# Order of work in four stages of a two-layer transformer kernel: quantised feed-forward, token projection, second attention, mixture of experts

**Profile.** The page is one execution under the profiler, slowest core; times in us unless marked ns, Lnnn a source line. Parts: engine busy times, 40 slices in busy tenths (PEclk is TensorE's granted clock), DMA queues, the critical chain, the costliest instruction groups (busy, mean ns, idle before and its releaser), DMA issues. The chain is left out here.

```text
span 5797.9 us, 139949 instructions
## 1 busy us (share of the span) xinstructions
PE 5047.6 (87%) x53862; PEld 3290.6 (57%) x53862; DVE 3899.8 (67%) x6898; ACT 3137.8 (54%) x4796; POOL 2453.7 (42%) x2096
## 2 busy tenths in 40 slices
PE   7788888888798799788889879997889999989994
PEld 3455555555576544477777768885532333346674
DVE  5999999999797855544444434444688888844424
ACT  5899999999655755322222223333435666642222
POOL 1788787888565533344444431113530000001214
PEclk9999999999999999799999999998789999999997
DMA  5202020110211233323333321112652222232256
GB/s 171 54 24 43 17 46 24 33 27 17 65 55 46 72 136 148 150 101 105 105 104 102 105 101 44 55 44 66 151 150 43 46 45 45 43 97 72 76 162 187
DMA packets 442677, 460.53 MB, mean 79 GB/s; under 512 B 228546, under 2 KB 377528, under 8 KB 433840
## 3 DMA queue, kind: packets, MB, share of 16 engines
q1 hardware_dynamic: 419984, 401.14, 24.5%
q0 software_dynamic: 8192, 25.17, 1.2%
q10 hardware_dynamic: 13856, 25.37, 1.2%
HBM read 278.15 MB, written 173.39 MB: 78 GB/s over the span
## 5 line engine op out<-in xcount | busy, mean ns | idle before, releaser
L539 POOL TENSOR_SCALAR attn_u<-attn_rel,attn_aux 128x1024 f32<-128x1024 f32 x512 | 1088.7, 2127 | 258.9 <-DVE attn_nm L568 248.1
L694 PE MATMUL attn_tp<-attn_ident,attn_pr 128*128 128x128 f32 x4096 | 571.1, 283 | 221.3 <-ACT attn_pt L630 219.2
L3426 DVE TENSOR_REDUCE attn_mx<-attn_mp 128x1 f32<-128x512 f32 x1024 | 652.6, 685 | 92.9 <-PE attn_mp L3505 91.9
L694 PEld LDWEIGHTS attn_tp<-attn_ident,attn_pr 128*128 128x128 f32 x4096 | 440.6, 142 | 457.9 <-ACT attn_pt L630 319.2
L560 DVE SCALAR_TENSOR_TENSOR attn_u<-attn_rel,attn_aux,attn_u 128x1024 f32<-128x1024 f32 x512 | 677.6, 1324 | 15.6 <-DVE attn_nm L568 7.3
L3490 ACT ACTIVATE attn_pt<-attn_st 128x1024 f32<-128x1024 f32 x512 | 506.5, 1022 | 284.5 <-PE attn_st L3516 284.0
L654 ACT ACTIVATE attn_pr<-attn_pr,attn_nm 128x1024 f32<-128x1024 f32 x512 | 622.4, 1216 | 51.1 <-DVE attn_nm L568 50.9
L568 DVE CUSTOM_DVE_ANT_0 attn_pr<-attn_u,attn_s 128x1024 f32<-128x1024 f32 x512 | 619.6, 1210 | 23.0 <-DVE attn_u L560 10.6
L630 ACT ACTIVATE attn_pt<-attn_tp 128x512 f32<-128x512 f32 x1024 | 585.7, 661 | 6.0 <-PE attn_tp L694 3.2
L3505 PE MATMUL attn_mp<-attn_kt,attn_qt 96*128 96x512 bf16 x1024 | 371.9, 394 | 18.3 <-DMA attn_qt<-s_q 17.5
L1686 PE MATMUL gin_pw<-gin_w,gin_xt 128*128 128x512 f32 x768 | 343.9, 601 | 3.2 <-ACT gin_qkv L1638 3.2
(11 more groups left out here) (542 smaller groups left out, 10728.1 us busy)
## 6 DMA issues: line engine op xcount, KB each, us to landing
s_qkv<-gin_qkv SPq DMA_DIRECT2D x32, 1536.0 KB, 5.0
core_qk<-s_qkv SPq DMA_DIRECT2D x32, 1024.0 KB, 5.1
attn_qt<-s_q SPq DMA_DIRECT2D x384, 64.0 KB, 3.0
attn_kt<-s_k SPq DMA_DIRECT2D x192, 128.0 KB, 4.6
moe_rows<-s_hid_s SPq DMA_DIRECT2D x78, 256.0 KB, 2.8
core_arow<-s_alr SPq DMA_DIRECT2D x32, 512.0 KB, 3.7
core_grow<-s_gar SPq DMA_DIRECT2D x32, 512.0 KB, 3.6
core_vv<-s_qkv SPq DMA_DIRECT2D x32, 512.0 KB, 3.5
```

Source lines behind the costliest of these rows:

```text
L539: pool.tensor_scalar(u[:, x % 4], rel[:, z % 2, 1], aux[:, s, 4 + NH + h:5 + NH + h], aux[:, s, 4 + 2 * NH + h:5 + 2 * NH + h], ALU.mult, ...
L694: ins = pe.transpose(tp[k][:, n], pr[:, x % BUF, (4 * k + n) * P:(4 * k + n + 1) * P], ident[:])
L3426: dve.reduce_max(mx[w % 2][:].rearrange("p h t a -> p (h t a)")[:, j:j + 1], bank(("row", number))[:], AX.X).then_inc(m["max_done"], 1)
```

**Old kernel.**

| | before |
|---|---|
| median of 3 runs | 5806.1 us (5803.22 to 5812.38) |
| the profiled execution's own time / its span | 5799.72 / 5797.9 us |
| busy TensorE | 5047.6 us (87%) |
| busy VectorE | 3899.8 us (67%) |
| busy ScalarE | 3137.8 us (54%) |
| busy GpSimd | 2453.7 us (42%) |
| mean granted TensorE clock | 0.954 of full speed |

**Task.**

```python
def _L0_ffn_ref(x, w_gate, w_up, w_down):        # stage_ffn0
    def _act_quant(x):
        scale = 127.0 / jnp.clip(jnp.max(jnp.abs(x), axis=-1, keepdims=True), 1e-05)
        xq = jnp.clip(jnp.round(x * scale), -128.0, 127.0) / scale
    ...
    gate = jax.nn.silu(_bitlinear(x, w_gate))
    up = _bitlinear(x, w_up)
    return _bitlinear(gate * up, w_down)

def gated_delta_net(h, Wq, Wk, Wv, Wb, Wa, A_log, dt_bias, Wg, o_norm_w, Wo):   # its inputs: stage_gdn_in
    q = l2norm(jax.nn.silu(h @ Wq).reshape(b, s, H, DK))
    k = l2norm(jax.nn.silu(h @ Wk).reshape(b, s, H, DK))
    v = jax.nn.silu(h @ Wv).reshape(b, s, H, DV)
    beta = jax.nn.sigmoid(h @ Wb)
    g = -jnp.exp(A_log) * jax.nn.softplus(h @ Wa + dt_bias)
    ...

def _L1_ffn_ref(src, ...):
    attn = jnp.einsum('bhqd,bhkd->bhqk', q, k) / np.sqrt(DH)    # stage_attn1
    attn = jax.nn.softmax(attn, axis=-1)
    sa = jnp.einsum('bhqk,bhkd->bhqd', attn, v)
    ...
    x = _rmsnorm(src + sa @ Wo, norm1_w)                       # stage_moe
    shared = _swiglu(flat @ W_shared_in) @ W_shared_out
    topv, topi = jax.lax.top_k(p_expert, TOPK)                 # 2 of 8 experts
    w = jnp.zeros((S, E), flat.dtype).at[jnp.arange(S)[:, None], topi].set(topv)
    h = _swiglu(flat @ W1_shared)
    for e in range(E):
        routed = routed + h @ W2_experts[e] * w[:, e:e + 1]
```

**Modification.**

- `stage_ffn0`: ScalarE rounds the transposed tokens (tile 2) before the transposed hidden values (tile 5); TensorE transposes the tokens before the hidden values and the down product.
- `stage_gdn_in`: the loads of tokens are issued two pairs ahead, the second pair's before the loop. In the last pair the first half of the last gates' series stands between the sum of squares and the wait for its root.
- `stage_attn1`: keys are loaded before the identity; the first queries are loaded from ScalarE's queue. In the slot where a group of sums begins (n == LAG), `weigh` stands behind both pairs of transposed scores, not behind the first.
- `stage_moe`: TensorE's `prefix` goes behind the fourth inner product, VectorE's `places` behind the fourth gating product.

```diff
--- before.py
+++ after.py
@@ -1340,17 +1340,17 @@
                     act.wait_ge(m["g_mm"], t + 1)
                     need(act, "h_done", t - 1)
                     act.activation(two(hg[:, t % 2]), pg[:], ACT.Silu, scale=sx[:, t % 4, 0:1]).then_inc(m["g_c"], 1)
+                t = tile(2)
+                if t is not None:
+                    act.wait_ge(m["xt_mm"], t + 1)
+                    need(act, "u_mm", t - 1)
+                    act.activation(xqt[:, t % 2], px[:], ACT.Identity, bias=rnd[:]).then_inc(m["xt_c"], 1)
                 t = tile(5)
                 if t is not None:
                     act.wait_ge(m["ht_mm"], t + 1)
                     need(act, "out_mm", t - 1)
                     act.activation(hqt[:, t % 2].rearrange("p k n -> p (k n)"), ph[:].rearrange("p a n -> p (a n)"), ACT.Identity, bias=rnd[:]
                                    ).then_inc(m["ht_c"], 1)
-                t = tile(2)
-                if t is not None:
-                    act.wait_ge(m["xt_mm"], t + 1)
-                    need(act, "u_mm", t - 1)
-                    act.activation(xqt[:, t % 2], px[:], ACT.Identity, bias=rnd[:]).then_inc(m["xt_c"], 1)
                 t = tile(4)
                 if t is not None:
                     act.wait_ge(m["hs_done"], t + 1)
@@ -1378,6 +1378,13 @@
                         for k in range(KD):
                             ins = pe.matmul(pu[:, n], xqt[:, t % 2, k], wu[:, k, n * 512:(n + 1) * 512], start=k == 0, stop=k == KD - 1)
                     ins.then_inc(m["u_mm"], 1)
+                t = tile(2)
+                if t is not None:
+                    pe.wait_ge(m["xu_done"], t + 1)
+                    need(pe, "xt_c", t)
+                    for c in range(KD):
+                        ins = pe.transpose(px[:, c], xu[:, t % 2, c * P:(c + 1) * P], ident[:])
+                    ins.then_inc(m["xt_mm"], 1)
                 t = tile(5)
                 if t is not None:
                     pe.wait_ge(m["hu_done"], t + 1)
@@ -1393,13 +1400,6 @@
                     for k in range(KI):
                         ins = pe.matmul(po[:, 0:D], hqt[:, t % 2, k], wd[:, k], start=k == 0, stop=k == KI - 1)
                     ins.then_inc(m["out_mm"], 1)
-                t = tile(2)
-                if t is not None:
-                    pe.wait_ge(m["xu_done"], t + 1)
-                    need(pe, "xt_c", t)
-                    for c in range(KD):
-                        ins = pe.transpose(px[:, c], xu[:, t % 2, c * P:(c + 1) * P], ident[:])
-                    ins.then_inc(m["xt_mm"], 1)
 
 
 GH = 8
@@ -1467,9 +1467,10 @@
                                    (alog[:], d["L1_attn_A_log"].partition_broadcast(P), "gb_in"),
                                    (dtb[:], d["L1_attn_dt_bias"].partition_broadcast(P), "gb_in")):
                 sp.dma_start(dst, src).then_inc(m[name], 16)
+            load(1)
             for p, last in pairs(sp):
-                if not last:
-                    load(p + 1)
+                if not last and not next_to_last(p):
+                    load(p + 2)
                 for z in range(2):
                     for k in (z * NC + NC - 2, z * NC + NC - 1):
                         hold(sp, r.passed, m[f"pw_c{k % 4}"], p * PER + k // 4 + 1)
@@ -1584,6 +1585,8 @@
                     dve.tensor_scalar(nq[:, z], nq[:, z], 1e-6, None, ALU.add).then_inc(e["nq"][z], 1)
                     if z == 0 and not last:
                         first(p + 1)
+                    if last and z:
+                        series(1, gates[1], 0)
                     dve.wait_ge(e["rq"][z], p + 1)
                     link(dve.tensor_scalar(rq[:, z, 0:GH], rq[:, z, 0:GH], DK ** -0.5, None, ALU.mult))
                     v = qkv[:, z, 0:2 * GD].rearrange("p (h e) -> p h e", e=DK)
@@ -1592,8 +1595,7 @@
                     if next_to_last(p):
                         series(0, gates[0], z)
                 link.done()
-            for n in range(2):
-                series(1, gates[1], n)
+            series(1, gates[1], 1)
             dve.wait_ge(m["alr_c"], 1)
             dve.wait_ge(m["zeros"], 1)
             for n in range(2):
@@ -3359,9 +3361,9 @@
                 sp.dma_start(d["at1"][bass.ds(u * S + (w % 2) * W, W), :].rearrange("(t p) c -> p t c", p=P),
                              row[:, w % 2]).then_inc(m[f"out{w % 2}"], 16)
 
+            load_k(sp, 0, 0)
             sp.dma_start(ident[:], d["ident"]).then_inc(m["id_in"], 16)
-            load_k(sp, 0, 0)
-            for w in range(3):
+            for w in range(1, 3):
                 load_q(sp, 0, w)
             load_v(0, 0)
             negated_maxima(0, 0)
@@ -3469,6 +3471,7 @@
 
         @block.scalar
         def _(act):
+            load_q(act, 0, 0)
             act.sem_inc(m["exp_done"], 2)
 
             def evacuate(v, w):
@@ -3554,7 +3557,7 @@
                             score_columns(v, w, n, a)
                             if at:
                                 score_rows(v, at[0], 4 * at[1] + 2 * a + 1, 1)
-                            if a == 0 and x >= LAG:
+                            if a == (n == LAG) and x >= LAG:
                                 weigh(v, x - LAG)
                         if n == 3 and w:
                             transpose_sums(v, w - 1)
@@ -3979,8 +3982,8 @@
                     first_norm(nxt)
                 if i is not None:
                     product(4 * i + 2)
+                    product(4 * i + 3)
                     places(i)
-                    product(4 * i + 3)
                     first_acc(i)
                     if i % HALF == HALF - 1:
                         tables(i // HALF)
@@ -4183,8 +4186,8 @@
                 if i is not None:
                     inner(4 * i + 1)
                     inner(4 * i + 2)
+                    inner(4 * i + 3)
                     prefix(i)
-                    inner(4 * i + 3)
                 if nxt is not None:
                     turn_x(nxt)
                 if i is not None:
```

**Outcome.** The edit saved 1.2% of the run time.

| | before | after |
|---|---|---|
| median | 5804.66 us (4 runs, 5796.66 to 5812.38) | 5733.88 us (4 runs, 5729.95 to 5734.83) |
| ratio after / before, 95% interval | | 0.9879 (0.9868 to 0.9891) |
| span of the profiled execution | 5797.9 us | 5733.0 us |
| busy TensorE / VectorE / ScalarE | 5047.6 / 3899.8 / 3137.8 us | 5035.2 / 3899.0 / 3136.9 us |
| mean granted TensorE clock | 0.954 | 0.957 |

The kernel is 71 us faster, 1.2%, by the medians of this comparison. The forecast of 5755 us lies 21 us above the time, and its range began at 5740. The work of VectorE and ScalarE is the same; that TensorE's busy time falls by 12.4 us although its program has the same instructions is the first hint that some of them ran at another clock.

A forecast was written before the change was run, and what follows sets the result against it. The prediction took TensorE to bound all four stages or nearly so. Its terms, 26 + 16 + 2.5 + 5 + 2 = 51.5 us, took 5806 to 5754.5, or 5755 us, with a range of 5740 to 5778.

The forecast's parts named there:

- The moe term: In stage_moe, an inner product fills TensorE's 1.62 us wait for the choice of experts: 26 us less over 16 pairs.
- The attention term: In stage_attn1, weighing later avoids TensorE's 0.62 us wait for ScalarE's evacuation, 16 us; queries issued beside keys, 2.5 us.
- the start: At the start of stage_attn1 TensorE waited 17.46 us for queries; issuing them beside the keys gives 2.5 us.
- The feed-forward term: In stage_ffn0, earlier tokens shorten ScalarE's and TensorE's loop, so VectorE caps the 4.43 us period: 5 us over 32 tiles.
- The token stage: In stage_gdn_in, earlier loads give nothing and the series in the last pair gives 2 us.
- the earlier loads: In stage_gdn_in, loading tokens earlier gives nothing despite VectorE's 0.79 us wait, as what follows needs GpSimd.
- the series: In stage_gdn_in's last pair, the gates' series fills the 3.02 us wait for a root: 2 us.
- The strongest way to slower: Delayed weighing and `places` starve VectorE of row maxima and delay scatters, taking the time to 5843 us; slower: 0.02.

**Why the forecast was too small.**

The forecast was 51.5 us less, the measured change 71 us less. The direction was right, and the waits that it named went in all four stages; what failed is the size of the largest term, for which it had half of the mechanism.

**The moe term, forecast 26 us, measured 45 us in its phase: the step that failed.** (The whole stage gave 39 us by the trace, the part alone 47 us by its median.) In this phase TensorE works through 16 pairs of token tiles, and in each it counts the earlier tokens of each expert, for which it waited for VectorE's choice of experts. The forecast priced that wait at its own length in the list of waits, 1.62 us in each pair, and the speed of the products behind it at nothing. The main cause of the difference is TensorE's clock: in the kernel before, the wait of 1.5 to 1.6 us was followed in about every second pair by products at 1.2 GHz. The same two products of 512 columns took 3.36 us behind one wait, at a granted clock of 0.62 and 0.53, and 1.96 us behind another, at 1.00. Pairs followed each other at 24.65 us where the clock fell and at 22.95 us where it did not. With the wait filled by 28 us of unneeded products, and no other change, all pairs but the last and one with extra work were 22.95 us apart, and the kernel became 11 us faster than before. With the count behind the fourth inner product, and so without the wait, they are 21.07 us apart. So the sum should have been 16 x 1.88 us for the wait and 9 x 1.70 us for the clock (eight of the 15 intervals between pairs, and once behind the last pair), 30 + 15 = 45 us, which is what the phase shortened by. The wait's own part is 1.88 us rather than 1.62; the list counts idle time from a modelled end of the product before it, and where the other 0.26 us lie stays open.

The row that would have told it was there: the phase's granted clock was 0.96 to 0.97 over seven pairs at a time, with no wait of TensorE but this one, and its pairs came at 22.95 or 24.65 us. The forecast used only the wait's total. The Trainium skill says in "Perfetto Trace Analysis", section "Matmul Optimizations", that the matmul engine scales its power with utilization, so that matmuls should run back to back in batches; this trace agrees, with 3.36 us against 1.96 for the same products. By that rule a wait of TensorE costs its length and what runs slowly behind it.

With both moves in stage_moe alone the kernel took 5760 us against 5808, and with the other three stages' changes alone 5783: the moe part is two thirds of the whole gain. With only TensorE's count moved it took 5764 us, 43 us less than before, with an interval that overlaps that of both moves; VectorE's move has no part in it that shows.

**What was given back.** The second phase of stage_moe, which no edit touches and the forecast put at nothing, took 261.8 us before and 265.7 to 267.9 us in the three kernels with the count moved; with the old order it took 263.5 us (the other three parts alone) and 263.2 us (the wait filled). From 100 us into that phase on, TensorE was busy for 15.5 of 20 us in the changed kernel and for 19.2 before. It stood still there for 4.5 us, for ScalarE, and its next products took 3.78 us, at a granted clock of 0.50, in place of the 1.89 us of their like a little earlier:

```profile
5572.91 1.89 PE L4173 MATMUL moe_ub<-moe_w,moe_rt 128*128 x8
...
5579.76 3.78 PE L4173 MATMUL moe_ub<-moe_w,moe_rt 128*128 x8 [4.51 <-ACT moe_rt L4038]
```

So the clock is lost here too. Such a stop, of 2.8 to 4.5 us, stands at that place in the traces of all five other kernels, with either order, and only in the one trace of the kernel before does it not. The medians have no room for it as a cost of the move: both moves alone gave 47 us, and the first phase shortened by 46. So it isn't shown that the change gave anything back; what stops ScalarE stays open.

**The attention term, forecast 16 + 2.5 us, measured 17.8 us.** TensorE had waited 0.62 us in each of 31 groups of sums for ScalarE to evacuate the group before. With the first weighing of a group behind both pairs of transposed scores, groups follow each other every 23.53 us in place of 24.12, so 0.59 us of it came back each time; without the start the stage gained 17.3 us, where the forecast had kept 3 of 19 us for row products that wait for a bank. The start gives 0.5 us instead of 2.5: the forecast said that issuing the queries beside the keys would save their issue, and it did, but the identity now goes out last, and TensorE waits for it (16.96 us in place of 17.46).

**The feed-forward term, forecast 5 us, measured 6.2.** The forecast said that VectorE's own work would be the bound once its idle 0.17 us in a period was gone, and it is; the period fell from 4.43 to 4.22 us.

**The token stage, forecast 0 for the earlier loads and 2 us for the series, measured 0.1 to 0.2 in all.** The forecast said that GpSimd's root of the norms, 2.9 us long, holds up what follows, so that tokens that land earlier wait for it: VectorE's wait for them, 0.79 us, went, and its next wait, for GpSimd, rose from 0.95 to 1.81. The gates' series of operations did fill VectorE's last wait for a root: from the last sum of squares for the norms to the end of the last scan the stage went from 12.3 to 10.1 us. But that sum came 2.1 us later in the stage than before, which the forecast did not have. 1.2 us of that is at the start, where the first tokens landed later (statistics 3.5 us into the stage in place of 2.3), in both kernels that have this change of the token stage. Why stays open.

The strongest way to slower that was named, a VectorE starved of the products whose row maxima it takes and late scatters, did not happen: VectorE waits less for these products (65.6 us in the attention, 84.2 before).

**What to carry to other kernels.**

Where TensorE waits regularly, look at the granted clock over the same stretch and at the spacing of several periods, not of one: a wait of 1.6 us here cost 1.9 us always and 1.7 us more in half of the periods. Work that doesn't depend on the awaited result belongs ahead of the wait; if there is none, even useless products of the wait's length paid here, 11 us net. And a load that lands earlier gives nothing while the engine behind it has another wait to serve first.

**What the runs showed of the hardware.**

- TensorE's granted clock fell to half behind an idle stretch of 1.49 or 1.56 us in a program that was otherwise dense. It did so in 8 of 15 intervals between pairs with the same instructions, in the kernel before as in the changed one with the old order of the moe stage, though not in the same pairs, and stretches of the same 1.56 us stood before both kinds. What picks the pairs stays open.
- The slow piece that is shown began 0.9 us after TensorE had begun to work again, and a pair with such a piece took 1.70 us more.
- Filling the stretch kept the clock at 1.00 throughout, with 28 us more of products and 11 us less time.
